# Gathers over dense windows of the sorted edges, with tables for the buffer of each product

## What was changed

Each block's edges (with room for 30 blanks) follow one another without rounding up in a dense order, which is cut into NW = 1576 windows of 128. One gather is done for each window. The units stay: a unit is the part of one window that belongs to one block, in its own 128 slots of the table, so there are at most one unit per window and one more for each block end (NG stays 1624, 203 steps). A window that two blocks share is gathered once and multiplied twice.

- Placement: a block starts at `128 * block + edges ahead` in the table.
- `t_dst` now covers all windows. For each 128 units the table is loaded once more in another order (`load_groups`), and a selection (`choose_rows`) and two products (`merge`) bring the row numbers of units together in their windows (`place_dense`).
- `dest_i` now holds four tables, by partition: block of a unit, units that must be summed before a pair of windows is free, windows that must have landed for a unit, and buffer of a unit. PE loads two of them with 8 values each per step.
- The ring `rows` has 32 buffers as before, in 16 pairs with a semaphore each. SP waits for each pair, adds to `landed`, waits for `summed` of the pair 12 back and adds to `freed`, for which POOL waits.
- The DMAs that SP issued in the loop are issued by ACT; the first loads of the expert stage too, at step 200 instead of 199.
- `R` starts from the bias row; `widen` adds xn to R, so `xnb` is gone with its store and loads, and `read` has one operation fewer.
- `finish` of the last group lies ahead of the last step's additions; `spread_of(2)` moved ahead of `prefer(1)`. At the loop's start the loads are in another order.

```diff
-NG = (NE + NB * (ROOM + P - 1)) // P
-STEPS_G = -(-NG // HALF)
+NW = -(-(NE + NB * ROOM) // (2 * P)) * 2
+STEPS_G = -(-(NW + NB - 1) // HALF)
 NG = STEPS_G * HALF
-ROWS = 4
+NW = max(NW, NG - NB)
+NW += NW % 2
+WPAIRS = NW // 2
+RINGW = 32
+RPAIRS = RINGW // 2
+FREED_LAG = 12
...
             load_groups(0)
             load_groups(1)
             sp.dma_start(raws[0][:, 0:FIRST, :], table[:, 0:FIRST, :]).then_inc(first_in, 16)
-            zero_sums(0, UNDER)
             load_slots(0)
             load_x(xa, 0, GB, xa_in)
+            start_sums(0, UNDER)
             load_slots(1)
-            load_x(xf, 0, GB, xf_in)
+            load_groups(2)
+            load_groups(3)
...
+            sp.wait_ge(dest_done, 2)
+            for k in range(WPAIRS):
+                sp.wait_ge(gathered[k % RPAIRS], (k // RPAIRS + 1) * 32)
+                sp.sem_inc(landed, 2)
+                n = k - FREED_LAG
+                if 0 <= n < WPAIRS - RPAIRS:
+                    if n % HALF == 0:
+                        _, upto = nc.values_load_multi_w_load_instructions(
+                            dest_i[32:33, n:n + HALF], [mybir.EngineType.SP], min_val=1, max_val=NG,
+                    sp.wait_ge(summed, upto[n % HALF] & (2 * P * HALF - 1))
+                    sp.sem_inc(freed, 1)
...
-            for s in range(STEPS_G):
-                a, h = s // WIN % 2, s % ROWS
-                if s % WIN == 0 or s * HALF == FIRST:
-                    pool.wait_ge(dst_done, converted(s))
-                for j in range(HALF):
-                    if j % 2 == 0 and s >= ROWS:
-                        pool.wait_ge(summed, (s - ROWS) * UNITS + j // 2 + 1)
+            for k in range(WPAIRS):
+                if 2 * k % P == 0:
+                    pool.wait_ge(dense_done, 2 * k // P + 1)
+                if k >= RPAIRS:
+                    pool.wait_ge(freed, k - RPAIRS + 1)
+                for w in (2 * k, 2 * k + 1):
                     pool.indirect_dma_start(
-                        out=rows[h][:, j, :], out_offset=None, in_=support,
-                        in_offset=bass.IndirectOffsetOnAxis(ap=t_dst[a][:, col:col + 1], axis=0)).then_inc(gathered[h][j // 2], 16)
+                        out=rows[:, (w + 1) % RINGW, :], out_offset=None, in_=support,
+                        in_offset=bass.IndirectOffsetOnAxis(ap=t_dst[:, w:w + 1], axis=0)).then_inc(gathered[k % RPAIRS], 16)
...
+            def number(lo, hi):
+                for c in range(lo, hi):
+                    last = pe.matmul(ps[6][:, c:c + 1], lhsT=gflags[0:NB, c * P:(c + 1) * P], rhs=ones[0:NB, 0:1], start=True, stop=True)
+                last.then_inc(flags_summed, 1)
+
+            def merge(c, to):
+                n, m = min(P, NG - c * P), min(P, NW - c * P)
+                more = c + 1 < LOADS
+                pe.wait_ge(dense_ready, min(c + 2, LOADS))
+                last = pe.matmul(to[:, 0:m], lhsT=row_of[c % 2][0:n, :], rhs=sel[c % 2][0:n, 0:m], start=True, stop=not more)
+                if more:
+                    n = min(P, NG - (c + 1) * P)
+                    last = pe.matmul(to[:, 0:m], lhsT=row_of[(c + 1) % 2][0:n, :], rhs=sel_over[(c + 1) % 2][0:n, 0:m], start=False, stop=True)
+                last.then_inc(dense_summed, 1)
...
             def sum_half(s):
+                _, slot = nc.values_load_multi_w_load_instructions(
+                    dest_i[96:97, s * HALF:(s + 1) * HALF], [mybir.EngineType.PE], min_val=0, max_val=RINGW - 1,
+                _, upto = nc.values_load_multi_w_load_instructions(
+                    dest_i[64:65, s * HALF:(s + 1) * HALF], [mybir.EngineType.PE], min_val=1, max_val=NW,
                 pe.wait_ge(hot_done, s + 1)
                 for q in range(UNITS):
-                    pe.wait_ge(gathered[h][q], (s // ROWS + 1) * 32)
+                    pe.wait_ge(landed, upto[q * 2 + 1] & (2 * P * HALF - 1))
                     if s:
                         pe.wait_ge(carried, (s - 1) * HALF + (q + 1) * 2)
                     for t in range(2):
-                        last = pe.matmul(ps[q][:, t * D:(t + 1) * D], lhsT=hot[o][:, q * 2 + t, :], rhs=rows[h][:, q * 2 + t, :],
+                        last = pe.matmul(ps[q][:, t * D:(t + 1) * D], lhsT=hot[o][:, q * 2 + t, :],
+                                         rhs=rows[:, ds(slot[q * 2 + t], 1), :].rearrange("p a d -> p (a d)"),
                                          start=True, stop=True)
-                    last.then_inc(summed, 1)
+                    last.then_inc(summed, 2)
...
+            def load_part(w, part):
+                lo, hi = part * PART, min((part + 1) * PART, NG - w * WT)
+                act.wait_ge(conv_done, w)
+                if lo < hi:
+                    act.dma_start(raws[w % 2][:, lo:hi, :], table[:, w * WT + lo:w * WT + hi, :]).then_inc(raw_in[w % 2], 16)
...
-                if n:
-                    dve.wait_ge(xnb_stored, n * 16)
-                dve.tensor_tensor(out=xb2[:, 0:nb, :], in0=xn[:, 0:nb, :], in1=wide(6, nb), op=ALU.add).then_inc(xnb_ready, 1)
+                dve.wait_ge(carried, (s + 1) * HALF)
+                there = R[:, n * GB:n * GB + nb, :]
+                seq(dve.tensor_tensor(out=there, in0=there, in1=xn[:, 0:nb, :], op=ALU.add))
...
+            dve.wait_ge(iota_done, 1)
+            dve.tensor_scalar(out=gflags[0:NB, 0:2 * P], in0=iota_g[0:NB, 0:2 * P], scalar1=gcol[0:NB, 0:1],
+                              scalar2=None, op0=ALU.is_gt).then_inc(flags_done, 1)
+            dve.wait_ge(flags_summed, 1)
+            relate(0, 2)
+            choose_rows(0)
+            choose_rows(1)
+            place_dense(0, ps[5])
             convert(0, 0, FIRST)
...
                 k, nb = g % 3, blocks(g)
-                dve.wait_ge(xb_in[g % 2], 16 * (g // 2 + 1))
                 dve.wait_ge(y_in[k], 16 * (g // 3 + 1))
-                base = xb[g % 2]
-                seq(dve.tensor_tensor(out=base[:, 0:nb, :], in0=R[:, g * GB:g * GB + nb, :], in1=base[:, 0:nb, :], op=ALU.add))
-                dve.scalar_tensor_tensor(out=y[k][:, 0:nb, :], in0=base[:, 0:nb, :], scalar=0.0, in1=y[k][:, 0:nb, :],
+                dve.scalar_tensor_tensor(out=y[k][:, 0:nb, :], in0=R[:, g * GB:g * GB + nb, :], scalar=0.0, in1=y[k][:, 0:nb, :],
                                          op0=ALU.max, op1=ALU.add).then_inc(v_done, 1)
```

More of the change, by code:

```diff
@@ L394, in program @@
         y = [work[:, k, :].rearrange("p (t d) -> p t d", d=D) for k in range(3)]
-        xb = [work[:, 3 + k, :].rearrange("p (t d) -> p t d", d=D) for k in range(2)]
         late.close()
@@ L520, in program @@
         raw_in = [sem(f"raw_in{k}") for k in range(2)]
-        gathered = [[sem(f"gathered{h}{q}") for q in range(UNITS)] for h in range(ROWS)]
-        xb_in = [sem(f"xb_in{k}") for k in range(2)]
+        gathered = [sem(f"gathered{k}") for k in range(RPAIRS)]
+        raw_g_in = [sem(f"raw_g_in{k}") for k in range(2)]
+        landed = sem("landed")
+        freed = sem("freed")
+        dense_ready = sem("dense_ready")
+        dense_summed = sem("dense_summed")
+        dense_done = sem("dense_done")
         y_in = [sem(f"y_in{k}") for k in range(3)]
@@ L707, in _ @@
-            store_resid(FULL)
+            sp.wait_ge(dest_done, 2)
[7 more added lines that the diff above has]
+                            dest_i[32:33, n:n + HALF], [mybir.EngineType.SP], min_val=1, max_val=NG,
+                            skip_runtime_bounds_check_because="two windows more than before, and a sum over NB rows of flags that are 0 or 1")
+                    sp.wait_ge(summed, upto[n % HALF] & (2 * P * HALF - 1))
+                    sp.sem_inc(freed, 1)
@@ L729, in _ @@
             store_v(0)
-            load_xb(2)
             sp.wait_ge(resid_stored, STORES)
@@ new lines, in _ @@
+            for k in range(2):
+                w = WPAIRS // 2
+                last = pe.matmul(ps[(4, 7)[k]][:, 0:w], lhsT=ones[0:NB, :], rhs=gflags[0:NB, k * w:(k + 1) * w], start=True, stop=True)
+            last.then_inc(flags_summed, 1)
+            pe.wait_ge(dest_done, 2)
+            def sum_half(s):
+                o = s % HOTS
+                _, slot = nc.values_load_multi_w_load_instructions(
+                    dest_i[96:97, s * HALF:(s + 1) * HALF], [mybir.EngineType.PE], min_val=0, max_val=RINGW - 1,
+                    skip_runtime_bounds_check_because="five bits of a window's number")
+                _, upto = nc.values_load_multi_w_load_instructions(
+                    dest_i[64:65, s * HALF:(s + 1) * HALF], [mybir.EngineType.PE], min_val=1, max_val=NW,
+                    skip_runtime_bounds_check_because="a unit's number less the blocks ahead of it, of which each has a unit")
@@ new lines, in store_resid, with load_expert @@
+            def store_resid(g):
+                row = g * (GB * P)
+                act.wait_ge(mix_done, g + 1)
+                act.dma_start(resid[row:row + blocks(g) * P, :].rearrange("(t p) d -> p t d", p=P),
```

(20 more changed lines are left out.)

295 lines of the change are left out of this document (167 added, 128 removed).

## The program it belongs to

```python
xn = _layernorm(x)
# graph part
support = xn @ weight
msgs = edge_weight[:, None] * support[dst]
agg = segment_sum(msgs, src, 6250)
g = relu(agg + bias + xn)
# linear attention and a dense feed-forward layer over xn
m = mix(xn)
x = x + g + m
# top-2 of 8 experts over _layernorm(x)
x = x + experts(_layernorm(x))
```

## Where the time went without the edit

| | us |
|---|---|
| three runs, median (lowest, highest) | 3013.38 (3010.82, 3016.15) |
| the profiled execution, its own time | 3015.1 |
| its span, first to last instruction | 3013.4 |
| busy in the span: PE, POOL, DVE, ACT | 2294.0, 2116.7, 1881.0, 1298.6 |
| granted TensorE clock, mean | 0.875 |

### Profiler output for the unedited kernel

How to read it: one execution, slowest core, us unless ns; L and a number is a source line. 1 busy time by engine, 2 the same in 40 slices (tenths; PEclk the granted TensorE clock), 3 DMA queues, 4 the chain that set the end, 5 groups by cost and what they waited for, 6 DMA issues and landing times.

```text
span 3013.4 us, 39345 instructions
## 1 busy us (share of the span) xinstructions
PE 2294.0 (76%) x11608; PEld 1693.2 (56%) x11608; DVE 1881.0 (62%) x4463; ACT 1298.6 (43%) x2940; POOL 2116.7 (70%) x2055
## 2 busy tenths in 40 slices
PE   5777629777778787787877868778788674999997
PEld 4555516454445564554645545555465453888886
DVE  8888916555565757667576585765766537566421
ACT  4555116545443444443434444434444331555543
POOL 1677777777777777777777777777777773566653
PEclk9889759889978898998989889889799775999999
DMA  4311055544454444454444544544444366565552
GB/s 143 98 56 53 17 124 125 125 120 118 114 120 116 119 115 117 118 132 118 117 121 119 128 117 118 133 118 118 118 113 117 112 199 215 126 155 131 111 101 40
DMA packets 419080, 352.12 MB, mean 117 GB/s; under 512 B 253182, under 2 KB 360372, under 8 KB 418740
## 3 DMA queue, kind: packets, MB, share of 16 engines
q0 software_dynamic: 104128, 244.42, 30.4%
q1 hardware_dynamic: 306180, 97.07, 14.4%
q10 hardware_dynamic: 8560, 8.09, 0.8%
HBM read 284.10 MB, written 59.71 MB: 114 GB/s over the span
## 4 chain that ended last, share of the span: by engine, by line
PE 28%; POOL 23%; DVE 11%; issue 11%; DMA 10%; DVEq 1%; ACT 1%; SPq 1%; POOLq 0%; ACTq 0%
POOL rows L849 22%; PE ps L1064 8%; DMA rows<-support,t_dst 6%; PE ps L1138 6%; DVE R L1786 4%; PE ps L1254 4%; DMA out<-y_w,zt 3%; PE ps L1242 3%; PE ps L1130 3%; PE ps L1098 1%; POOL out L891 1%; PE ps L1081 1%; DVE xnT L1846 1%; PE ps L1110 1%; DVE is_low L1771 1%
## 5 line engine op out<-in xcount | busy, mean ns | idle before, releaser
L849 POOL DMA_INDIRECT rows<-support,t_dst x1624 | 1582.4, 974 | 494.7 <-issue 463.6
L1064 PE MATMUL ps<-rows,hot 128*128 128x256 f32 x3248 | 930.8, 436 | 385.4 <-DMA rows<-support,t_dst 252.1
L1786 DVE TENSOR_TENSOR R<-R,ps 128x256 f32 x1624 | 682.4, 420 | 685.6 <-PE ps L1064 481.1
L1064 PEld LDWEIGHTS ps<-rows,hot 128*128 128x128 f32 x3248 | 665.4, 215 | 633.1 <-DMA rows<-support,t_dst 350.0
L1411 ACT ACTIVATE hot<-is_low,t_w 128x128 f32<-128x128 bf16 x1624 | 690.8, 514 | 183.2 <-DVE is_low L1771 111.0
L826 POOL DMA_INDIRECT slots<-rec,st_pos x176 | 246.7, 1402 | 152.4 <-ACT rec L1324 71.0
L891 POOL DMA_INDIRECT out<-y_w,zt x105 | 166.8, 1589 | 170.4 <-DMA out<-y_w,zt 85.1
L1254 PE MATMUL ps<-w_all,h_t 128*128 x840 | 197.4, 388 | 1.9 <-DVE y_w L2126 1.9
L1242 PE MATMUL ps<-zt_t,w_sel 128*128 128x256 f32 (+1 forms) x912 | 193.7, 366 | 2.1 <-ACT zt_t L1490 2.1
L1130 PE MATMUL ps<-xnT,w_sb 128*128 128x512 f32 (+1 forms) x416 | 184.1, 599 | 0.0
L1138 PE MATMUL ps<-w_sb,uT 128*128 128x256 f32 x784 | 177.8, 386 | 0.0
(11 more groups left out here) (299 smaller groups left out, 2724.6 us busy)
## 6 DMA issues: line engine op xcount, KB each, us to landing
rows<-support,t_dst POOLq DMA_INDIRECT x1624, 2.7
zt<-routed SPq DMA_DIRECT2D x48, 268.0 KB, 2.9
xa<-in_x SPq DMA_DIRECT2D x24, 512.0 KB
w_all<-in_L_ffn_W SPq DMA_DIRECT2D x16, 512.0 KB, 11.0
xin<-in_x SPq DMA_DIRECT2D x16, 384.0 KB
support<-sup_sb ACTq DMA_DIRECT2D x16, 384.0 KB, 2.6
xf<-in_x SPq DMA_DIRECT2D x12, 512.0 KB
xnb<-xb SPq DMA_DIRECT2D x12, 512.0 KB, 3.4
```

The costliest lines, as they stand in the source:

```text
L849: pool.indirect_dma_start(out=rows[h][:, j, :], out_offset=None, in_=support, in_offset=bass.IndirectOffsetOnAxis(ap=t_dst[a][:, col:col + ...
L1064: last = pe.matmul(ps[q][:, t * D:(t + 1) * D], lhsT=hot[o][:, q * 2 + t, :], rhs=rows[h][:, q * 2 + t, :], start=True, stop=True)
L1786: dve.tensor_tensor(out=there, in0=there, in1=ps[q][:, t * D:(t + 1) * D], op=ALU.add).then_inc(carried, 1)
```

## A guess before measuring

The number of gathers was taken to bound the loop. 3013.4 - 60.0 + 1.8 - 5.2 + 1.0 = 2951.0 us, less 0.7 (half the stretching) and 1.5 (half the later reads), gave 2949, range 2938 to 2972.

## On the chip

The edit saved 2.3% of the run time.

| | before | after |
|---|---|---|
| runs, median (lowest, highest), us | 3014.77 (3010.82, 3018.15), four | 2946.18 (2941.09, 2949.01), four |
| the profiled execution, its own time | 3015.1 | 2941.09 |
| its span | 3013.4 | 2939.4 |
| busy PE, POOL, DVE, ACT | 2294.0, 2116.7, 1881.0, 1298.6 | 2289.1, 2055.0, 1884.9, 1300.7 |
| granted clock, mean | 0.875 | 0.876 |

The ratio is 0.9772, with a 95% interval of 0.9758 to 0.9785: 2.3% faster. The forecast was 2949 us, in a range of 2938 to 2972.

A forecast was written before the change was run, and what follows sets the result against it.

The forecast's parts named there:

- What bounds the kernel: Gather loop: the number of gathers sets the time, POOL issuing them 1.25 us apart without waiting for a buffer.
- The gathers' term: Gather loop: 48 of 1624 gathers go, at 1.25 us each, -60.0 us (-61.4 by the other end).
- Table loads on PE: PE's queue, each step: two loads and 12 register operations, 1.88 us, hidden, so 0 (bounds 0 and 382 us).
- The relay over SP: Path from landed gather to product: SP's waits and semaphore additions are hidden by the 40 us ring, 0.
- the transfers on ACT's queue: Gather loop: transfers moved from SP stand between ACT's one-hots, but ACT works two steps ahead of PE, 0.
- Start of the loop: Before the first gather: a new 4.1 us chain of small operations, first gather near 414.6, +1.8 us (0 to +5).
- First sums: Loop start on PE: sums begin at 444 to 450 us, so POOL isn't held, 0 (bounds 0 and +12).
- Rival 1: Loop start: first sums come after POOL's ring is full, so POOL stands still once; up to 2966 us, chance 0.13.
- Head of the expert stage: Last sum to first expert product: -5.2 us for `finish` and three `read`s, +1 for ACT's loads.
- The charge of ACT's weight loads: Loop's tail: ACT's first expert loads end near 2498, just when the first L1465 is due; +1 us (0 to +6).
- Later reads: Expert stage after the first three `read`s: the dropped operations lie beside PE's work, 0 (-3 to 0).

The follow-up runs named there:

- the kernel with pieces: The changed kernel with six DVE operations with two SBUF inputs cut, the comparison and four big additions into four pieces, `qphi<-qphi,qneg` into two; 2935.9 us, ratio 0.9761.

## Afterwards

### Why the prediction held, point by point

- **What bounds the kernel: right. The gathers' term: 12 us too small.** They keep a gap of 0.305 us and a median of 0.946; 48 x 1.251 = 60.0 us of the 73.1 are theirs, and 46.1 - 32.9 = 13.2 are stretch. The step that failed is "DVE's work per unit stays as it is, so I take 1.25", and with it the 0.7 us (half of the stretching's part in the 48 gathers) as the share that could go. I read rightly from the earlier trace rows that the stretch belongs to DVE's operations, and wrongly concluded that it therefore stays. It is set by where they fall. The run that took out gathers alone had 36.8 us, within the changed kernel's 28.7 to 38.7 and below the 46.1 and 48.7 of before, so taking gathers out can by itself shift the rhythm that far. Nobody planned it: that it was a gain is luck, though a repeatable one. The gather in the earlier trace rows could have told the mechanism: the first of the two `qphi` operations there ran, by the trace, from 1002.82 to 1003.51, which is 0.27 us past 1003.10 + 0.13, and the gather was 0.27 over 0.946. The Trainium skill's page ("SBUF — State Buffer", section "Who interferes with whom") says of tensor-tensor both that it has no 2-port mode and that with two SBUF inputs it contends with GpSimd's reads; I had used the first half only. The page also infers that a tensor-tensor doesn't stall a DMA issued by GpSimd; here it did, and the measurement decides.
- **Table loads on PE: 0, right.** Two a step take 0.591 and 0.587 us on PE's queue, a register operation 0.046; six a step made no difference either. I had no row for PE and took the one of DVE, which was right for the loads (0.597), and 0.057 for 0.046.
- **The relay over SP and the transfers on ACT's queue: 0, right within the loop.** Every gap before a gather is 0.30 us, whichever engine it is put down to.
- **Start of the loop: +1.8 forecast, +4.3 measured, within 0 to +5.** Two terms were mis-sized. The flags took 2.15 us instead of 0.4, held by POOL's fill of `iota_x`, which the change itself moves beside them (0.34 us without). The rest of the chain, 414.68 to 419.01, took 4.3 us where I had 3.7: the flags' products 1.0 for 0.8, and from the copy's end to the gather's start 0.28, which I had left out. `iota_g` was ready when forecast: 412.3 (410.81 + 1.52), 3.8 us after the start of the last scatter, as 410.4 is after 406.6.
- **First sums: 0, right.** At 447.9 us, before the 419.0 + 40 = 459 at which POOL's ring would be full. Rival 1 did not come about, by 11 us.
- **Head of the expert stage: -4.2 forecast, -4.6 + 3.3 = -1.3 measured.** The -5.2 for `finish` and three `read`s is near: putting the `read`s' operation back costs 4.0 (3.66 in the sum), and `finish` lies at 2423.03 to 2424.68, ahead of the last additions that end at 2431.06; no run puts it back. The charge of ACT's weight loads was looked for in the wrong place. I asked whether the weights come in time, not what their 4 MB do to the transfers beside them: the last gather landed after 6.8 us instead of 2.7. Moving them away gives 2.7 us and takes 3.0.
- **Later reads: 0, right as far as can be told.** The 5.8 us there are hardly more than what the kernel before shows against itself (454.9 and 449.4).
- The sum came out well since errors of +1.9, +2.5 and +3.3 stood against -12.4 and -4.3, and since the median lies 5 us above the profiled execution.

What stays open: why the gathers of the changed kernel's loop fall as well as they do, when a gather waits for a whole row of operations and when for one, and whether the missing xnb loads save anything in the expert stage.

### What to carry to other kernels

Find which engine never waits for data, by the idle times before its operation and not by its share of busy time, count its operations, and price a removed one at its median plus its gap. What its operations take beyond the median is a term of its own: look up which neighbour each long one stands beside, and expect a change of rhythm to redraw it, for better or worse, by a third of its size. When a queue of transfers or a POOL fill is moved, ask what runs beside it at its new place, besides whether it is in time there.

### What the runs showed of the hardware

- A gather issued by POOL waits, 0.13 us into itself, until a DVE operation with two SBUF inputs that is then running has ended: exact to 0.05 us in 527 of the 528 cases of the table. Under a DVE operation with one input in PSUM it doesn't wait: 345 cases in the changed kernel, none over 0.01 us.
- Among operations that follow each other without a gap the gather mostly gets in behind the first (104 cases in the kernel with pieces), but in sixteen it waited for two to five, up to 1.22 us.
- The other way round, a DVE operation from SBUF to SBUF of two elements took 0.93 instead of 0.17 us under POOL's fill and ended with it; one that read PSUM took 0.22 under the same fill.
- Loads of 8 values into PE's registers, 0.59 us each, were free here with six in a step of 9.9 us, in a loop in which PE waits for gathered rows (226.8 us in all).
